# Three quarters of a row scatter moved beside the last stage of a graph kernel, with loads that wait for counts made from the indices

**Profile.** The page is one execution under the profiler, slowest core; times in us unless marked ns, Lnnn a source line. Parts: engine busy times, 40 slices in busy tenths (PEclk is TensorE's granted clock), DMA queues, the critical chain, the costliest instruction groups (busy, mean ns, idle before and its releaser), DMA issues.

```text
span 3735.5 us, 45186 instructions
## 1 busy us (share of the span) xinstructions
PE 1853.9 (50%) x7096; PEld 980.7 (26%) x7096; DVE 2240.7 (60%) x4346; ACT 863.5 (23%) x1716; POOL 2810.4 (75%) x2465
## 2 busy tenths in 40 slices
PE   4980006777767777688888633333333333330000
PEld 1220002222233333332332433333333333330000
DVE  5990007777757777677778744444444444442996
ACT  0003305555533333211111111111111111111432
POOL 5777767777757777677777588888888888887775
PEclk9995558888878888866666555555555555555555
DMA  4619926666668877767777433333333333325995
GB/s 170 217 60 350 318 60 178 190 180 179 188 162 207 212 200 212 183 202 212 206 210 214 101 58 57 58 58 57 54 54 56 56 55 55 53 32 173 367 373 201
DMA packets 547303, 581.75 MB, mean 156 GB/s; under 512 B 332692, under 2 KB 351039, under 8 KB 547246
## 3 DMA queue, kind: packets, MB, share of 16 engines
q1 hardware_dynamic: 215530, 247.18, 22.0%
q10 hardware_dynamic: 212548, 260.06, 20.6%
q0 software_dynamic: 119168, 73.96, 14.1%
HBM read 336.87 MB, written 235.06 MB: 153 GB/s over the span
## 4 chain that ended last, share of the span: by engine, by line
POOL 52%; issue 23%; PE 8%; DMA 7%; DVE 7%; POOLq 1%; ACT 1%; SPq 1%; ACTq 0%; DVEq 0%
POOL work L499 27%; POOL agg L542 17%; POOL y_d L547 8%; PE psum L986 2%; PE psum L985 2%; PE psum L974 2%; DMA work<-table,first_g 2%; DMA work<-xpos,src_g 1%; DVE psum L1356 1%; DVE psum L1341 1%; PE psum L947 1%; DMA xl<-agg 1%; DMA work<-table,last_g 1%; POOLq L187 1%; DMA work<-in_x_dram 1%
## 5 line engine op out<-in xcount | busy, mean ns | idle before, releaser
L542 POOL DMA_INDIRECT agg<-work x392 | 667.0, 1702 | 119.9 <-issue 119.9
L1209 DVE TENSOR_TENSOR_SCAN work<-work,psum 64x512 f32<-64x512 f32 x485 | 606.4, 1266 | 166.9 <-PE psum L986 124.9
L947 PE MATMUL psum<-ident,work 64*128 64x64 f32 x1960 | 243.8, 265 | 781.2 <-DVE work L1209 778.1
L547 POOL DMA_INDIRECT y_d<-work,dst_s x392 | 411.9, 1051 | 149.8 <-issue 118.2
L499 POOL DMA_INDIRECT work<-in_x_dram,dst_g x392 | 382.9, 977 | 143.1 <-issue 118.9
L499 POOL DMA_INDIRECT work<-table,last_g x392 | 374.1, 954 | 139.5 <-issue 116.1
L499 POOL DMA_INDIRECT work<-xpos,src_g x392 | 374.1, 954 | 133.6 <-issue 109.7
L499 POOL DMA_INDIRECT work<-table,first_g x392 | 374.2, 955 | 133.3 <-issue 115.0
L947 PEld LDWEIGHTS psum<-ident,work 64*128 64x128 f32 x1960 | 184.1, 166 | 1101.3 <-issue 1101.3
L1313 DVE TENSOR_TENSOR work<-src_f,work 128x4 int32<-128x4 f32 x98 | 17.5, 179 | 540.3 <-DMA agg<-work 539.2
L985 PE MATMUL psum<-work,ident 128*128 128x512 f32 (+1 forms) x392 | 283.9, 815 | 29.4 <-DVE work L1209 28.7
(11 more groups left out here) (144 smaller groups left out, 3423.2 us busy)
## 6 DMA issues: line engine op xcount, KB each, us to landing
work<-same_d SPq DMA_DIRECT2D x392, 128.0 KB, 3.1
xl<-agg SPq DMA_DIRECT2D x96, 520.0 KB, 8.0
work<-in_x_dram ACTq DMA_DIRECT2D x72, 512.0 KB, 5.3
agg<-fill ACTq DMA_DIRECT2D x49, 520.0 KB
agg<-fill ACTq DMA_DIRECT2D x98, 260.0 KB
xpos<-work ACTq DMA_DIRECT2D x48, 528.0 KB, 5.0
part_d<-work ACTq DMA_DIRECT2D x98, 256.0 KB
table<-work ACTq DMA_DIRECT2D x196, 128.0 KB
```

The source lines that it names most:

```text
L542: gp.indirect_dma_start(agg_d[j % 2][:, :], bass.IndirectOffsetOnAxis(ap=add_i[m % 4][:, j:j + 1], axis=0), ga[m % 4][:, j * G:(j + 1) * G ...
L547: gp.indirect_dma_start(y1_d[:, :], index(dst_s, 3, n, j), yy[u][:, j * F:(j + 1) * F], None, bounds_check=N - 1, oob_is_err=False).then_i ...
L947: last = nc.tensor.transpose(bank[:, j * F:(j + 1) * F], rows_t[0:F, j * P:(j + 1) * P], ident[0:F, 0:F])
L1209: v.tensor_tensor_scan(back(out_[0:F, :], l), back(flags[0:F, :], l), back(data[0:F, :], l), start, ALU.add, ALU.max).then_inc(done, 1)
```

**Starting point.**

- median of three runs: 3729.68 us (3728.72 to 3734.95)
- profiled execution, its span: 3737.34 us, 3735.5 us
- first scatter, last add issued: 2091.4 us, 3407.8 us
- 2700 to 3200 us, the edge stage: GpSimd, VectorE, PE, DMA: 409.8, 232.0, 183.6 of 500 us, 0.34
- 3500 to 3600 us, the last stage: GpSimd, VectorE, ScalarE, DMA: 77.7, 92.8, 40.8 of 100 us, 0.99 (369 GB/s)
- granted PE clock in both: 0.50

**Reference program.**

```python
# x (100000, 64); src, dst (50000,), dst sorted: dst = 100000 * u**2, u uniform
# first layer: three edge convolutions, each followed by a segment max over dst
msg = relu(concat([x[dst], x[src] - x[dst]], -1) @ W + b)
out = segment_max(msg, dst);  x = concat([x, where(isfinite(out), out, 0)], -1)   # three times
y1 = layernorm(x_in + max(x.reshape(n, 64, 4), -1))
# second layer, over the same edges
agg = segment_sum(edge_weight[:, None] * y1[dst], src, n) @ weight + bias
y2 = layernorm(y1 + agg / max(norm(agg), 1e-12))
```

**Modification.** y1 of the edges stays in SBUF, in the tile xl (scale3 writes it there). Of each chunk's four scatters one is issued in the edge stage; the other three of all chunks follow after the last add, in the order of dst, while the last stage already runs. The first stage works out from dst, for each node group, how many scatters on each of four semaphores its y1 rows need; SyncE reads these counts and waits for them ahead of each load of y1. The product for the second layer uses y1 before its scaling, and the edge weight carries the scale. In the last stage PE adds the two tables into PSUM by products with the identity, VectorE takes the residual add over, and the buffers are five deep instead of eight.

```diff
+Y_EARLY = 1
-        F_DEEP = 8
+        F_DEEP = 5
+        f_psum = [psum[:, 2 * q:2 * q + 2, :].rearrange("p b (k f) -> p (b k) f", f=F) for q in range(4)]
...
+            def load_y(n):
+                rows_in = [sp.value_load(need_i[0:1, q * (NG + 1) + n:q * (NG + 1) + n + 1],
+                                         min_val=16 * uses(q) * Y_EARLY + 16 * (TPC - Y_EARLY),
+                                         max_val=16 * TPC * uses(q)) for q in range(4)]
+                for q in range(4):
+                    sp.wait_ge(q3["d_y"][q], rows_in[q])
+                    sp.nop(nofuse=True)
+                u = n % F_DEEP
+                sp.dma_start(grp[u][0][0:parts_of(n), :], group(y1_d, n)).then_inc(f_yin[u], 16)
+            slots(NG + 1, [(load_sums, 0), (load_y, 1)])
...
             for n in range(NCH + Z_LATE):
                 m = n - Z_LATE
...
-                for j in (0, 2):
-                    if m >= 0:
-                        add(m, j)
-                        add(m, j + 1)
-                    if n < NCH:
-                        scatter(n, j)
-                        scatter(n, j + 1)
+                    add(m, 0)
+                    add(m, 1)
+                if n < NCH:
+                    gp.wait_ge(q3["y_ready"], 3 * n + 3)
+                    for j in range(Y_EARLY):
+                        scatter(at_chunk(3, n), j, q3["d_y"][at_chunk(3, n) % 4])
+                if m >= 0:
+                    add(m, 2)
+                    add(m, 3)
+            gp.nop(nofuse=True).then_inc(phase_done, 1)
+            for chunk in range(NCH):
+                gp.wait_ge(q3["d_y"][chunk % 4], 16 * Y_EARLY * uses(chunk % 4) + 16 * (TPC - Y_EARLY) * (chunk // 4))
+                for j in range(Y_EARLY, TPC):
+                    scatter(chunk, j, q3["d_y"][chunk % 4])
...
-                gp.tensor_tensor(grp[u][1][0:m, :], grp[u][1][0:m, :], grp[u][2][0:m, :], ALU.add).then_inc(f_sum, 1)
-                gp.tensor_tensor(byf(grp[u][0])[0:m], byf(grp[u][1], G)[0:m, :, 0:F], byf(grp[u][0])[0:m], ALU.add).then_inc(f_h, 1)
...
+            def sum_f(n):
+                u, m = n % F_DEEP, parts_of(n)
+                pe.wait_ge(f_in[u], 32 * (n // F_DEEP) + 32)
+                if n >= 4:
+                    pe.wait_ge(f_y, 2 * (n - 4) + 2)
+                for h in range(2):
+                    at = h * (NPP // 2)
+                    for q in range(2):
+                        last = nc.tensor.matmul(f_psum[n % 4][0:m, at:at + NPP // 2, :], ident[0:m, 0:m],
+                                                byf(grp[u][1 + q], G)[0:m, at:at + NPP // 2, 0:F], start=q == 0, stop=q == 1)
+                last.then_inc(f_sum, 1)
...
+                v.tensor_tensor(wf3[u], st3[w][:, 3 * TPC:4 * TPC], cols(ew, 3, n), ALU.mult).then_inc(q3["y_ready"], 1)
+                v.tensor_tensor(xl_at(3, n), byf(yy[u]), spread(st3[w][:, 3 * TPC:4 * TPC], F), ALU.mult).then_inc(q3["y_ready"], 1)
...
+            def mean_f(n):
+                v.tensor_tensor(mean, byf(grp[u][1], G)[0:m, :, F:G], byf(grp[u][2], G)[0:m, :, F:G], ALU.add).then_inc(f_mean, 1)
+                v.tensor_tensor(byf(grp[u][1], G)[0:m, :, F:G], mean, mean, ALU.mult).then_inc(f_mean, 1)
+            def residual_f(n):
+                ve.wait_ge(f_yin[u], 16 * (n // F_DEEP) + 16)
+                ve.wait_ge(f_unit, 3 * n + 3)
+                v.tensor_tensor(av, av, byf(grp[u][0])[0:m], ALU.add).then_inc(f_h, 1)
...
+            slots(NG + 1, [(unit_f, 1), (residual_f, 1), (scale_f, 3), (variance_f, 2), (mean_f, 0), (norm_f, 0)])
```

More of the change, by code:

```diff
@@ L160, in build @@
         eps_ln = sb("eps_ln", [P, 1])
+        need_i = sb("need_i", [1, 4 * (NG + 1)], I32)
         zero = sb("zero", [P, 1])
@@ L214, in build @@
         zero_row = carve(HI)
+        n_slot = carve(4).bitcast(I32)
+        n_slotf = carve(4)
+        n_first = carve(NG + 1)
+        n_firstd = carve(1)[0:NCH, :]
         place[0] = 0
@@ L245, in build @@
         add_i = [carve(TPC).bitcast(I32) for _ in range(4)]
+        wf3 = [carve(TPC) for _ in range(4)]
         place[0] = before_p3
         a_h, a_c, a_s, a_st = (carve(width) for width in (NPP * F, NPP * F, NPP * F, NPP * 2))
-        F_DEEP = 8
[L256 to L260, removed]
+        F_DEEP = 5
+        place[0] = 0
+        grp = [[carve(NPP * F), carve(NPP * G), carve(NPP * G)] for _ in range(F_DEEP)]
+        stats = [carve(8 * NPP) for _ in range(F_DEEP)]
+        f_psum = [psum[:, 2 * q:2 * q + 2, :].rearrange("p b (k f) -> p (b k) f", f=F) for q in range(4)]
         def fx3(u):
@@ L362, in build, with slots @@
                   "add_i sum_ready ga_ready", "d_add", "d_in d_y")
-        f_in, f_out = ([sem(f"f_{t}{u}") for u in range(F_DEEP)] for t in ("in", "out"))
+        f_in, f_yin, f_out = ([sem(f"f_{t}{u}") for u in range(F_DEEP)] for t in ("in", "yin", "out"))
+        n_made, f_mean = sem("n_made"), sem("f_mean")
         f_sum, f_sq1, f_nrm, f_std1, f_unit, f_h, f_sq2, f_var, f_std2, f_y = (
             sem(f"f_{t}") for t in ("sum", "sq1", "nrm", "std1", "unit", "h", "sq2", "var", "std2", "y"))
+        def slots(total, stages):
+            for step in range(total + max(late for _, late in stages)):
+                for fn, late in stages:
+                    if 0 <= step - late < total:
+                        fn(step - late)
         block = ctx.enter_context(nc.Block())
@@ L451, in _, with load_sums @@
             phase_end(sp, 5)
[L454 to L460, removed]
+            for q in range(2):
+                sp.wait_ge(q3["d_add"][q], 32 * NCH)
+            def load_sums(n):
+                u = n % F_DEEP
+                if n >= F_DEEP:
+                    sp.wait_ge(f_out[u], 16 * (n // F_DEEP))
+                for q in range(2):
+                    sp.dma_start(grp[u][1 + q][0:parts_of(n), :], group(agg_d[q], n)).then_inc(f_in[u], 16)
+            def load_y(n):
[5 more added lines that the diff above has]
+                    sp.nop(nofuse=True)
+                u = n % F_DEEP
+                sp.dma_start(grp[u][0][0:parts_of(n), :], group(y1_d, n)).then_inc(f_yin[u], 16)
+            slots(NG + 1, [(load_sums, 0), (load_y, 1)])
             phase_end(sp, 6)
@@ L488, in _ @@
             iota(zero_row, [[0, Z_RUN], [P, Z_BLOCKS]], ZROW, 1)
+            iota(n_slot, [[-1, 4]], 4, 1)
+            iota(n_first, [[GR, NG + 1]], GR, 0)
             gp.wait_ge(c_dst, 1)
@@ L543, in add, with scatter @@
                                       ga[m % 4][:, j * G:(j + 1) * G], None, compute_op=ALU.add).then_inc(q3["d_add"][j % 2], 16)
[L545 to L548, removed]
+            def scatter(chunk, j, done):
+                gp.indirect_dma_start(y1_d[:, :], index(dst_s, 0, chunk, j), xl[:, (chunk * TPC + j) * F:(chunk * TPC + j + 1) * F],
+                                      None, bounds_check=N - 1, oob_is_err=False).then_inc(done, 16)
             for n in range(NCH + Z_LATE):
                 m = n - Z_LATE
-                if n < NCH:
-                    gp.wait_ge(q3["y_ready"], 2 * n + 2)
-                    stored(gp, q3["d_y"][n % 4], n, n // 4, 64, 4)
                 if m >= 0:
@@ L557, in _ @@
                     gp.wait_ge(q3["add_i"], m + 1)
-                for j in (0, 2):
-                    if m >= 0:
-                        add(m, j)
-                        add(m, j + 1)
-                    if n < NCH:
-                        scatter(n, j)
-                        scatter(n, j + 1)
-            for u in range(4):
[L566 to L575, removed]
-                gp.tensor_tensor(grp[u][1][0:m, :], grp[u][1][0:m, :], grp[u][2][0:m, :], ALU.add).then_inc(f_sum, 1)
[L578 to L581, removed]
-                gp.tensor_tensor(byf(grp[u][0])[0:m], byf(grp[u][1], G)[0:m, :, 0:F], byf(grp[u][0])[0:m], ALU.add).then_inc(f_h, 1)
-            stepped(gp, [(residual_f, 2), (sum_f, 0)], NG + 1, F_DEEP)
+                    add(m, 0)
[12 more added lines that the diff above has]
+                    scatter(chunk, j, q3["d_y"][chunk % 4])
+            for u in range(4):
+                gp.wait_ge(q3["d_y"][u], 64 * uses(u))
+            gp.wait_ge(phase_done, 25)
             phase_end(gp, 6)
@@ L835, in _, with square1_f, root1_f, square2_f @@
             phase_end(act, 5)
-            def square1_f(n, k, u):
-                m = parts_of(n)
+            def square1_f(n):
+                u, m = n % F_DEEP, parts_of(n)
                 act.wait_ge(f_sum, n + 1)
[L841 to L845, removed]
+                act.activation(byf(grp[u][1], G)[0:m, :, 0:F], f_psum[n % 4][0:m], ACT.Square).then_inc(f_sq1, 1)
+            def root1_f(n):
+                u, m = n % F_DEEP, parts_of(n)
                 act.wait_ge(f_nrm, n + 1)
-                act.nop(nofuse=True)
                 act.activation(stats[u][0:m, NPP:2 * NPP], stats[u][0:m, 0:NPP], ACT.Sqrt).then_inc(f_std1, 1)
-            def square2_f(n, k, u):
-                m = parts_of(n)
```

(88 more changed lines are left out.)

**Outcome.** The kernel now needs 3.4% less time.

The kernel after takes 3601.57 us (3600.13 to 3603.59, four runs) against 3729.2 us: ratio 0.9655, interval 0.9639 to 0.9672. It is 128 us faster; 202 us were forecast, and the time lies above the range of 3465 to 3595 us.

What follows compares the result with a forecast made beforehand. GpSimd's issues were taken to bound the edge stage, DMA engines and VectorE to be nearly full in the last. 3730 - 398 + 186 = 3518 us, plus some 10 for buffers: 3528 us, 8 in 10 between 3465 and 3595.

Steps and rivals of the forecast that it cites:

- Main cause of the gain: Edge stage: GpSimd's issues bound it; taking out 294 of 392 scatters at 1.35 us each saves 398 us.
- no new wait in the edge stage: Edge stage: adds on one table stay 4 us apart and land 3.2 us after issue, so none waits anew.
- 196 us more: Last stage: late scatters hold y1 loads, then VectorE bounds; 186 us more, plus some 10 us for fewer buffers.
- 10 for the buffers: Last stage: some 10 us added because buffers are five deep instead of eight.
- work that fits beside VectorE: Last stage: PE's four 512-column products per group, about 1.6 us each, fit beside VectorE's work.
- The rival to slower: Last stage: scatters take 2.5 us instead of 1.35, last 735 us, total about 3765 us; chance of slower 0.04.

Runs made afterwards that it cites:

- run 8: Not a label: the words are "a run 8 us over the median", the profiled execution of the kernel before the change, 3737.34 us.

**Why the direction was right and the size wrong.**

**Main cause of the gain, right.** GpSimd bounded the edge stage by its issues, and the change takes 294 scatters out of it. With all scatters put back and the rest of the change kept, the kernel took 3876.4 us, against 3601.6 us with them moved and 3731 us before: 275 us for the move, 145 us against it for the rest. In that run the four scatters of a chunk stood in a row, and its edge stage was 40 us longer than that of the kernel before; without these 40 us the move is worth about 235 us and the rest costs about 105, an estimate. Nearly all of that cost is the rebuilt last stage: 431.1 us from the last add to the end without a late scatter, against 327.7. The measured gain of 128 us is what is left of the two.

**The step that failed: no new wait in the edge stage.** The prediction held that two adds on one table are at least two add issues, 4 us, apart while a landing takes 3.2 us, so that the stage, from the first add to the last, would save the full 398 us. It saved 319: 980.7 us instead of 1299.9. Both figures of that step were too kind. The 4 us came from a mean with slow adds in it; a plain add in the kernel after issues in 1.55 us and a gap of 0.30, so two are 3.7 us. The 3.2 us were the landing of adds that met no loads; scatters had stood where the loads come. With the scatters gone the fourth add of a chunk is under way when SyncE's loads of 512 KB for a later chunk go out. It lands 4.7 us after its start in the median and holds the next one on its table: 88 waits, 103 us.

With four tables for the adds instead of two, so that an add hardly ever waits, the edge stage took 902.3 us, a saving of 397.6 us, and the kernel 3524.5 us (its last stage still loads two tables, which leaves half of the sums out). That landings are late by the loads was shown by making the 256 KB load of the three twice, in one run: waits 254.2 us instead of 103.0, the stage 1133.5 us. With the two other loads cut to one row each, the waits were 81.3 us and the stage 972.1, a smaller step than the theory asked for.

The page "DMA: Bandwidth & Descriptors" of the Trainium skill, section "Queues, rings and completion order", says that each DMA engine goes round the queues that have work for it and switches after a packet. The trace agrees in this much: in the kernel after, from 2600 to 2606 us, the adds' queue took 30.7% of the time of the 16 engines and the loads' queue 35.0%, and 256 KB more of loads per chunk raised the adds' waits by 151 us. No run here shows the turns themselves.

**The last stage: the size right, the bound only in part.** Forecast were 196 us more (186 and 10 for the buffers), measured 204. Without late scatters beside it the stage took 431.1 us; with two scatters of each chunk late, 196 in all, 481.1; with three, 294 in all, 532.1. The forecast let the group n of nodes, counted from 0, wait for the share sqrt((n+1)/49) of the late scatters, so that group 11 could go on 197 us after the last add; its y1 load was issued at 3260.0 us, 193.7 us after it. From there the forecast had VectorE bound a group at 7.9 us. The slot was measured as 8.0, but VectorE was busy for 172 of 200 us, so the agreement is partly luck. The chain that ended last goes through a round of other engines instead (start us, us, what):

```profile
3428.44 5.38 DMA work<-agg
...
3433.86 6.42 PE psum L1073 x8
3440.31 3.46 DMA out_dram<-work
...
3444.16 4.72 DMA work<-agg
...
3448.92 5.41 PE psum L1073 x8
3454.36 0.56 ACT work L860
3454.92 5.33 DMA out_dram<-work
...
3460.64 4.91 DMA work<-agg
```

The sums of a group are loaded and added on PE; ScalarE squares the result, and only behind this square does it issue the store of the group three before. With five buffer sets the load that waits for this store is that of the group two further on. So a round serves two groups: from the load at 3444.16 to the one at 3460.64 are 16.5 us, 8.2 us a group, and the round before it takes 15.7 us. PE's addition, 5.4 us here, taken as work that fits beside VectorE, is a link of this round, and so is the place of the store in ScalarE's order. With a sixth set the load that waits is that of the group three further on. The slot was then 7.7 us and VectorE busy for 183 of 200 us in the profiled run, but the total did not clearly move (3594.8 us, runs from 3585.5 to 3606.3), so how far the round alone bounds the stage stays open. A different order on ScalarE was not tried.

**The rival to slower did not come.** It asked for 2.5 us per late scatter, beside loads and stores at full rate. They took 984 ns and the 0.30 us gap each, and the last was issued at 3445.8 us, 380 us after the last add; 398 were forecast.

**What is not explained.** The first add came 22.3 us earlier, behind stages whose work the change hardly touches. The four gathers there sum to 1489.9 us of issue instead of 1505.3. In the runs of the changed kernel with one scatter of each chunk, or two, in the edge stage that add started between 2082.2 and 2092.9 us, and with all four, where more scatters stand ahead of the first add, at 2103.6; before, 2107.9, in one trace of a run 8 us over the median. How much of it is a gain stays open.

**What to carry to other kernels.**

Work that goes off a bounding queue also takes away the distance it kept between the things that stay: read the landing time of a chained DMA where it will then stand, beside the loads that it will meet, and read it by place: here the median over all adds rose only from 3.2 to 3.3 us, while every fourth add became 1.5 us later. Price a move and the rebuilding that makes it possible apart: here about 235 us gained and 105 us spent. A hole of waits is not free room when its place moves with what fills it: a second scatter behind the adds cost 86 of its 130 us, and more than it saved later.

**What was not expected of the hardware.**

The last group of nodes has 106 partitions instead of 128, and its loads are far slower, in the chain of the kernel after:

```profile
3532.69 4.68 DMA work<-agg
...
3547.82 20.35 DMA work<-agg
```

The load before it, one of a pair of 520 KB each, took 4.68 us; that of the last group, one of a pair of 430 KB each, 20.35 us, and in the kernel before 31.56 us. The same page of the Trainium skill, section "Why a DMA increments its semaphore by 16 and not by 1", says that a DMA runs on the largest number of engines up to 16 that divides the slowest dimension of both its source and its destination. By that rule 106 would give two, an estimate from that page. The trace agrees: from 3558 to 3568 us, while these loads ran and little else did, 12.8% of the time of the 16 engines was taken, about that of two engines, at 53 GB/s. No run here tried another split.

PE's granted clock, 0.50 through the edge stage, was 0.77 to 0.83 between 3200 and 3500 us of the kernel after, where PE had eight matmuls of 512 columns per group. Neighbouring groups differ by the clock's two levels, 1.2 and 2.4 GHz: the eight took 6.59 us from 3351.57, at a granted clock of 0.55 and with weight loads of 0.34 us, and 3.70 us from 3359.03, at 1.00 and with 0.19.
